# One block and a merged hand-over: self attention, cross attention and feed-forward in one float32 kernel

### What does this kernel compute?

```python
x = _layernorm(x + attn(x, Wq, bq, Wk, bk, Wv, bv, Wo, bo))             # causal softmax over 256 keys
x = _layernorm(x + xattn(x, ctx, ctx, Wq, bq, Wk, bk, Wv, bv, Wo, bo))  # the same, no mask
def _layer(x, wqkv, qs, ksc, wo, lg, lb, w1, b1, w2, b2):               # two of these
    q, k, v = split(shift_token(x) @ wqkv, 3)
    q, k = rotary_xpos(l2norm(q) * qs, l2norm(k) * ksc)
    x = x + local_attention(q, k, v) @ wo
    a, g = split((layernorm(shift_token(x)) * lg + lb) @ w1 + b1, 2)
    return x + (a * gelu(g)) @ w2 + b2
x = _layernorm(x + ffn(x))
```

### What was edited?

- Both setup and work stand in one block. The self weights come over two queues: Wq, Wk and Wv from SyncE, and x of the first sequence, Wo and the biases from ScalarE. The cross weights come on SyncE's queue behind the second part of x.
- TensorE lays out the self weights, then runs attention's steps to -1, with the first projection in them; the fold of the self biases and the transposes of the cross weights follow, and the fold of the cross biases comes behind step 0. What each first use needs is waited for there.
- The last steps of attention (from s = 15) and the first ones of the feed-forward are written out as one list of operations for each engine, in which the two are merged; feed-forward steps go on from b = 3 (VectorE from b = 1).
- The clearing of feed-forward buffers is in two parts. Writes to them that waited for the last normalised x now wait for attention's last transposed score (`scored`).
- GpSimd's preparation of the later weights, and one load of them, come three steps later.

```diff
-    def load(self, eng):
-        Wq, Wk, Wv, Wo, bq, bk, bv, bo = self.dram
-        for n, w in enumerate((Wq, Wk, Wv, Wo)):
+    def load_inputs(self, eng):
+        for n, w in enumerate(self.dram[0:3]):
             eng.dma_start(self.w_raw[:, n, :], w).then_inc(self.loaded, 16)
+
+    def load_rest(self, eng):
+        Wo, bq, bk, bv, bo = self.dram[3:8]
+        eng.dma_start(self.w_raw[:, 3, :], Wo).then_inc(self.loaded, 16)
...
             wT, source = attn[m // B].wT, (xT, xT if causal(m) else cT)
+            if m % B == 0:
+                eng.wait_ge(attn[m // B].spread_out, 1)
...
-            if b == 1:
-                late_loads()
-            elif b == 4:
+            if b == 7:
                 weights.load_hidden(eng, 1)
             if has(b - 3):
...
-
-
+        def clear_first():
+
+
+            attn_end.scored(eng)
+            eng.memset(v_tok[:, :, :, :, FD:FD + 1], 1.0).then_inc(pool_set, 1)
+            eng.wait_ge(pool_set, 1)
+            eng.memset(kT[:, :, :, 2, :], 0.0).then_inc(pool_set, 1)
+            eng.wait_ge(pool_set, 2)
+            eng.memset(v_back[64:128, :, 0, :, :], 0.0).then_inc(pool_set, 1)
+            eng.wait_ge(pool_set, 3)
+
+        def clear_rest():
             attn_end.over(eng)
-            clears = [(v_tok[:, :, :, :, FD:FD + 1], 1.0), (kT[:, :, :, 2, :], 0.0), (v_back[64:128, :, 0, :, :], 0.0),
-                      (hid[64:128, 2, :], 0.0),
-                      (weights.w2[0][64:128, 2, :], 0.0), (weights.w2[1][64:128, 2, :], 0.0)]
...
-            weights.split_later(eng, 3 * (b - 0) + 0)
+            weights.split_later(eng, 3 * (b - 3) + 0)
...
+def tensor_handover(a, f):
...
+    a.score_pair(15, 0)
+    a.project_out(13)
+    a.values(14, 2)
+    a.score_pair(15, 1)
+    a.values(14, 3)
+    a.score_pair(15, 2)
+    f.in_transposes(0)
+    a.max_transposes(15, 1)
+    a.score_pair(15, 3)
+    a.score_pair(15, 4)
+    a.out_transposes(14, 1)
+    f.project(0, 0)
+    a.score_pair(15, 5)
+    a.values(15, 0)
+    a.context_transposes(14)
+    f.in_transposes(1)
+    f.values_in(0, 0)
+    a.score_pair(15, 6)
+    a.values(15, 1)
+    a.score_pair(15, 7)
+    a.out_transposes(15, 0)
+    f.project(0, 1)
+    a.project_out(14)
+    a.values(15, 2)
+    a.values(15, 3)
+    f.values_in(0, 1)
+    a.out_transposes(15, 1)
+    f.values_in(1, 0)
+    a.context_transposes(15)
+    f.project(1, 0)
+    f.in_transposes(2)
+    a.project_out(15)
+    f.turn_over(0, "q", 0)
+    f.turn_over(0, "k", 0)
+    f.scores(0, 0)
+    f.turn_over(0, "k", 1)
+    f.project(1, 1)
+    f.turn_over(0, "q", 1)
+    f.scores(0, 1)
+    f.prob_transposes(0, 0)
+    f.turn_over(1, "q", 0)
+    f.values_in(1, 1)
+    f.scores(0, 2)
+    f.prob_transposes(0, 1)
+    f.turn_over(1, "k", 0)
+    f.project(2, 0)
+    f.values(0, 0)
+    f.values(0, 1)
+    f.scores(0, 3)
+    f.prob_transposes(0, 2)
+    f.out_transposes(0, 0)
+    f.scores(1, 0)
+    f.prob_transposes(0, 3)
+    f.in_transposes(3)
+    f.values(0, 2)
+    f.project(2, 1)
+    f.values(0, 3)
+    f.scores(1, 1)
+    f.turn_over(1, "q", 1)
...
+def scalar_handover(a, f):
...
+    a.roots(13)
+    f.high(0)
+    a.exps(15, 3)
+    a.exps(15, 4)
+    f.square(0, 0)
+    a.exps(15, 5)
+    a.evac_out(15, 0)
+    a.evac_context(14)
+    a.exps(15, 6)
+    a.evac_out(15, 1)
+    f.high(1)
+    a.exps(15, 7)
+    f.inverses(0, 0)
+    f.square(0, 1)
+    a.evac_out(15, 2)
+    a.evac_out(15, 3)
+    a.roots(14)
+    f.evac_values(0, 0)
+    f.evac_values(0, 1)
+    f.inverses(0, 1)
+    a.evac_context(15)
+    f.square(1, 0)
+    f.high(2)
+    f.evac_turned(0, "q", 0)
+    a.roots(15)
+    f.evac_turned(0, "k", 0)
...
+def vector_handover(a, f):
...
+    a.spread_maxima(15, 1)
+    a.statistics(13)
+    a.less_maxima(15, 1)
+    f.low(0)
+    a.normalize(14, 1)
+    f.turn_cos(0, 0)
+    f.sum_squares(0, 0)
+    f.turn_sin(0, 0)
+    f.low(1)
+    a.normalize(15, 0)
+    a.residual(14)
+    a.statistics(14)
+    f.turn_cos(0, 1)
+    f.sum_squares(0, 1)
+    f.turn_sin(0, 1)
+    a.normalize(15, 1)
+    a.residual(15)
+    a.statistics(15)
...
+def gpsimd_handover(a, f):
...
+    a.normed(13)
+    a.add_bias(14)
+    f.add_q(0, 0)
+    f.add_k(0, 0)
+    f.cap(0, 0)
+    f.clear_first()
+    f.scale_q(0, 0)
+    f.scale_k(0, 0)
+    a.normed(14)
+    a.add_bias(15)
+    f.add_k(0, 1)
+    f.cap(0, 1)
+    f.add_q(0, 1)
+    f.scale_k(0, 1)
+    f.scale_q(0, 1)
+    a.normed(15)
...
+                step, copy_values, late_loads, finish = ffn_sync(eng)
                 eng.dma_start(sh.ident[:, :], args["c_ident"]).then_inc(ident_loaded, 16)
-                attn[0].load(eng)
-                load_x(eng, 0)
+                attn[0].load_inputs(eng)
+                eng.dma_start(sh.ones_k[:, :], args["c_ones_k"]).then_inc(const_loaded, 16)
+                eng.dma_start(cm[:, 0, :], args["c_causal"]).then_inc(const_loaded, 16)
+                eng.dma_start(cm[:, 1, :], args["c_causal_T"]).then_inc(const_loaded, 16)
+                load_x(eng, 1)
+                attn[1].load_inputs(eng)
+                attn[1].load_rest(eng)
+                for part in (2, 3):
+                    load_x(eng, part)
+                for part in range(2):
+                    load_c(eng, part)
+                weights.load_early(eng)
...
+            @block.tensor
+            def _(eng):
+                a, f = attn_tensor(eng), ffn_tensor(eng)
+                eng.wait_ge(ident_loaded, 16)
+                attn[0].transpose(eng, sh)
+                for s in range(-3, HANDOVER):
+                    a.step(s)
+                    if s == -1:
+                        attn[0].fold(eng)
+                        attn[1].transpose(eng, sh)
+                    elif s == 0:
+                        attn[1].fold(eng)
+                tensor_handover(a, f)
+                for b in range(3, END):
+                    f.step(b)
...
+                load_x(eng, 0)
+                attn[0].load_rest(eng)
+                eng.preload_act_table_set("natural_log_exp_and_others")
+                a, f = attn_scalar(eng), ffn_scalar(eng)
...
+                a, f = attn_vector(eng), ffn_vector(eng)
                 eng.memset(sh.ones[:, :], 1.0).then_inc(ones_ready, 1)
                 eng.memset(sh.eps[:, :], EPS)
                 eng.wait_ge(ones_ready, 1)
                 attn[0].permute(eng)
                 attn[0].spread(eng, sh)
                 attn[0].add_fold(eng)
                 attn[1].permute(eng)
-                attn[1].spread(eng, sh)
-                attn[1].add_fold(eng)
...
+                for s in range(-3, HANDOVER):
+                    a.step(s)
+                    if s == 0:
+                        attn[1].spread(eng, sh)
+                        attn[1].add_fold(eng)
+                    elif s == M - 2:
+                        f.set_mask()
+                vector_handover(a, f)
+                for b in range(1, END):
+                    f.step(b)
```

More of the change, by code:

```diff
@@ L264, in bank_free, with scored @@
             eng.wait_ge(max_done, 8 * M)
-    end.over, end.bank_free = over, bank_free
+    def scored(eng):
+        eng.wait_ge(st_done, 8 * M)
+    end.over, end.scored, end.bank_free = over, scored, bank_free
     def gpsimd(eng):
@@ L270, in add_bias @@
             st, n = m // B, m % B
+            if n == 0:
+                eng.wait_ge(attn[st].ready, 1)
             if st == 0:
@@ L405, in score_pair @@
             if has(m):
+                if m == 0 and u == 0:
+                    eng.wait_ge(attn[1].ready, 1)
                 if u % 4 == 0:
@@ L410, in score_pair @@
                 if ahead == 0 and v == 0:
-                    eng.wait_ge(attn[1].ready, 1)
                     eng.wait_ge(sh.masks_set, 1)
+                if ahead == 0 and v == 1:
+                    eng.wait_ge(attn[0].ready, 1)
                 if v % 4 == 0:
@@ L533, in evac_expanded @@
             use = f"x{what}{gp}"
+            if m == 0 and what == "k":
+                eng.wait_ge(sh.const_loaded, 16 * sh.CONSTANTS)
             wait_bank(eng, filled_by=[(use, m)])
@@ L630, in step @@
                 evac_out(b - 1, 2)
-        return step
+        ops = Shared()
+        ops.step = step
+        ops.evac_context = evac_context
+        ops.evac_expanded = evac_expanded
+        ops.evac_out = evac_out
+        ops.evac_values = evac_values
+        ops.exps = exps
+        ops.roots = roots
+        return ops
     def vector(eng):
@@ L657, in spread_maxima @@
             hs = slice(8 * gp, 8 * gp + 8)
+            if m == 0 and gp == 0:
+                eng.wait_ge(sh.prepared, sh.PREPARED)
             eng.wait_ge(max_done, 8 * m + 4 * gp + 4)
@@ L1240, in step @@
                 add_k(b - 1, 1)
-            weights.split_later(eng, 3 * (b - 0) + 1)
+            weights.split_later(eng, 3 * (b - 3) + 1)
             if has(b - 1):
@@ L1249, in step @@
                 add_q(b, 0)
-            weights.split_later(eng, 3 * (b - 0) + 2)
```

(191 more changed lines are left out.)

128 lines of the change are left out of this document (86 added, 42 removed).

### What does the profiler show before the change?

The page is one execution under the profiler, slowest core; times in us unless marked ns, Lnnn a source line. Parts: engine busy times, 40 slices in busy tenths (PEclk is TensorE's granted clock), DMA queues, the critical chain, the costliest instruction groups (busy, mean ns, idle before and its releaser), DMA issues.

```text
span 648.3 us, 18293 instructions
## 1 busy us (share of the span) xinstructions
PE 592.0 (91%) x6866; PEld 450.9 (70%) x6866; DVE 481.8 (74%) x966; ACT 479.7 (74%) x1033; POOL 327.4 (51%) x413
## 2 busy tenths in 40 slices
PE   2889999999999999874899999999999999999865
PEld 1556777776666666543678888887888888887754
DVE  2277777778988888844688887887878787877554
ACT  0357777777888888762588889799797997969552
POOL 4023444444222222116997698666766666766240
PEclk9989999999999999987799999999999999999998
DMA  2700000000000100002111111011111011111011
GB/s 77 219 1 3 3 1 3 3 1 3 2 2 1 51 2 2 2 1 65 37 27 37 46 31 31 5 28 31 30 31 23 11 30 31 30 31 31 6 38 32
DMA packets 22034, 16.81 MB, mean 26 GB/s; under 512 B 9098, under 2 KB 19132, under 8 KB 21948
## 3 DMA queue, kind: packets, MB, share of 16 engines
q1 hardware_dynamic: 21222, 15.31, 9.3%
q10 hardware_dynamic: 726, 0.33, 0.2%
HBM read 7.15 MB, written 1.05 MB: 13 GB/s over the span
## 4 chain that ended last, share of the span: by engine, by line
PE 81%; ACT 7%; issue 4%; DVE 4%; DMA 1%; POOL 0%; POOLq 0%; SPq 0%; DVEq 0%; ACTq 0%
PE banks L1269 11%; PE banks L442 8%; PE banks L386 6%; PE banks L356 6%; PE banks L1354 5%; PE banks L1341 5%; PE banks L1302 5%; PE banks L1391 5%; PE banks L1373 4%; PE banks L1328 4%; PE banks L397 3%; PE banks L1410 3%; PE banks L344 2%; PE banks L1318 2%; PE banks L464 2%
## 5 line engine op out<-in xcount | busy, mean ns | idle before, releaser
L650 DVE TENSOR_REDUCE attn_negmax<-banks 128x4 f32<-128x1024 f32 (+1 forms) x128 | 136.8, 1085 | 23.0 <-PE banks L397 18.3
L568 ACT ACTIVATE attn_probs<-banks 128x1024 f32<-128x1024 f32 (+1 forms) x128 | 117.5, 918 | 18.9 <-PE banks L386 15.2
L1269 PE MATMUL banks<-ffn_wqkvS,ffn_hT 128*128 128x512 f32 x288 | 83.1, 427 | 8.1 <-DVE ffn_by_sin L1692 4.9
L295 POOL TENSOR_SCALAR_AFFINE_SELECT attn_probs<-attn_probs 128x512 f32<-128x512 f32 x64 | 40.8, 638 | 92.5 <-ACT attn_probs L568 92.5
L284 POOL TENSOR_SCALAR x_all<-attn_y,attn_mv,attn_rstd 128x128 f32<-128x128 f32 x32 | 25.2, 798 | 103.3 <-ACT attn_rstd L586 90.5
L1529 ACT ACTIVATE ffn_probs<-banks,ffn_negmax 128x128 f32<-128x128 f32 x256 | 73.1, 376 | 2.2 <-DVE ffn_negmax L1710 2.0
L386 PE MATMUL banks<-attn_qm,attn_ks 32*128 32x256 f32 (+1 forms) x512 | 62.6, 321 | 5.3 <-ACT attn_probs L568 2.8
L1269 PEld LDWEIGHTS banks<-ffn_wqkvS,ffn_hT 128*128 128x128 f32 x288 | 53.6, 199 | 18.7 <-issue 4.8
L442 PE MATMUL banks<-attn_probs,va 128*32 128x256 f32 (+1 forms) x1024 | 62.5, 362 | 3.4 <-issue 2.9
L375 PE MATMUL banks<-attn_ks,attn_qs 32*128 32x256 f32 (+1 forms) x512 | 62.9, 323 | 0.3 <-ACT attn_qs L538 0.3
L386 PEld LDWEIGHTS banks<-attn_qm,attn_ks 32*128 32x128 f32 x512 | 38.7, 185 | 30.1 <-issue 13.8
(11 more groups left out here) (180 smaller groups left out, 1552.9 us busy)
## 6 DMA issues: line engine op xcount, KB each, us to landing
ffn_v_back<-ffn_v SPq DMA_DIRECT2D x16, 260.0 KB, 3.3
ffn_v_back<-ffn_v SPq DMA_DIRECT2D x16, 130.0 KB, 3.1
ffn_wqkv<-in_L_ffn_wqkv_dram SPq DMA_DIRECT2D x2, 768.0 KB, 5.3
out_dram<-x_all SPq DMA_DIRECT2D x4, 256.0 KB, 2.3
h<-h SPq DMA_DIRECT2D x16, 63.5 KB
ctx_all<-in_ctx_dram SPq DMA_DIRECT2D x1, 768.0 KB, 7.0
x_all<-in_x_dram SPq DMA_DIRECT2D x1, 512.0 KB, 4.6
ffn_wo<-in_L_ffn_wo_dram SPq DMA_DIRECT2D x2, 256.0 KB
```

Of the source, the lines that this page charges most:

```text
L568: eng.activation(probs[:, u, :, :, q0:T], sh.banks[1][:, :].rearrange("p (b a q) -> p b a q", b=2, a=2)[:, :, :, q0:T], ACT.Exp, scale=SM_ ...
L650: eng.tensor_reduce(negmax[:, m % 2, t, 8 * gp:8 * gp + 8] .rearrange("p (a c b) -> p c b a", c=2, b=2)[:, jp, :, :], sh.banks[2 * (u % 2) ...
L1269: mm = eng.matmul(out, hT[:, v % 2, f, t * P:t * P + P], weights.wqkvS[v // B][:, e, column:column + INNER], start=(i == 0), stop=(i == 2))
```

### What were the times without the change?

| what | value |
|---|---|
| time of the profiled execution | 650.03 us |
| its span | 648.3 us |
| TensorE busy (PE) | 592.0 us, 91% |
| VectorE, ScalarE, GpSimd busy | 481.8, 479.7, 327.4 us |
| mean granted clock of TensorE | 0.975 |
| first instruction of the second block | 12.35 us |
| last exp of attention, start | 289.32 us |
| first feed-forward projection to its first scores (L1269 to L1318) | 300.23 to 316.60 us |

### Faster or slower?

New time over old: 0.9717, so faster.

The changed kernel takes 634.49 us, the median of 4 runs (632.76 to 634.92), against 652.23 us before (4 runs, 651.58 to 654.46). The ratio is 0.9717 with a 95% interval from 0.9687 to 0.9747: it is 2.8% faster.

What follows compares the result with a forecast made beforehand. The prediction took TensorE to bound the kernel for most of its length, except at the start and the hand-over. From 651.7 us it took 6 and 12.5 to reach 633.2, allowed for more waiting and forecast 634 us, range 626 to 642.

Steps and rivals of the forecast that it cites:

- The start: Setup up to the first expansion: projection near 9.1 us, expansion near 15 instead of 21.5; 6 us gained.
- The hand-over: From attention to feed-forward: projection near 282, some 18 us sooner, about 5 us lost again; 12 to 13 us gained.
- 5 us given back: At the hand-over: sharing ScalarE with the last exps and VectorE with the last normalisations, in-order queues waiting, costs about 5 us.
- the 21 us that could be had at most: From 280 to 325 us: TensorE's 30.94 busy us are about 24 at full clock, so 21 of 45 us bound the gain.
- The way to the other side: Hand-over list blocks ScalarE or VectorE behind an unready feed-forward operation: last attention batch slips 16 us, about 655 us; slower 0.02.
- the 0.8 us of more waiting: Whole kernel: allowance for a little more waiting, taking the sum of 633.2 us to the forecast 634.

### Why was the prediction right, and which of its terms were off?

**The main cause is the merged order at the hand-over.** With the order alone put back and all the rest of the change kept, the kernel took 647.4 us instead of 634.5, so the order is worth 13.0 us of the 17.7, given the new waits that came with it; the merged order with the old waits was not run. In the kernel before each engine finished attention before it began the feed-forward, and the two chains stood one behind the other: the last maximum at 279.0, the first feed-forward projection at 300.23. Now that projection starts at 279.76, and its chain through ScalarE, VectorE and GpSimd runs while attention's last exps, transposes and projections are done. From 280 to 325 us TensorE is busy for 39.37 us instead of 30.94.

- **What bounds the kernel.** The prediction said that TensorE bounds it but for the start and the hand-over, and that both could gain. That held: from 60 to 250 us TensorE is busy for 97 to 98% in both kernels, and from the third sequence to the last of attention the changed kernel's lead goes only from 3.50 to 3.68 us.
- **The start, predicted at 6 us.** The first expansion was to come near 15 us and came at 15.15, from 21.46. But the first projection was to start near 9.1 and started at 10.46. The load was seen 1.07 us sooner and not 1.4. VectorE's four small copies behind it took 0.32 to 0.35 us each instead of 0.17 to 0.20, which cost 0.6 us. GpSimd was casting the expander at the same time, up to 7.59, and in the kernel before it was done when the copies began. In two other traces of the old start one copy began at 7.32 and 7.35, during the casts, and took 0.33 and 0.31 us; the three behind it took 0.17 to 0.18. That the casts slow the copies fits this, though in two other traces of the new start the first copy took only 0.20 us beside them, and no run was made to test it. And the chain left out a step: x is transposed only behind the self weights' transposes, at 9.20, and its copy by ScalarE ended at 10.31, 0.3 us behind the weights' own copy. The timeline names a VectorE operation as what released the projection; that operation ended 0.08 us after the copy, but the projection waits for an earlier one of VectorE and for the copy. The start was sized too large: alone it gave 4.3 us (647.2 us against 651.6), 4.4 us with the old order and the new waits, and 5.6 us on top of the new hand-over (634.5 against 640.0). In the trace its 6.3 us at the first expansion were 3.5 us at the third sequence. The layout of the cross weights behind the first projection may have taken part of that: without it, the third sequence's high part came 0.2 to 1.5 us sooner than in three traces with it. Another part goes with TensorE's clock between 28 and 46 us, which stayed at half for 3 us in some executions and for 7 or 10 us in others.
- **The hand-over, predicted at 12.5 us.** The projection was to start near 282, 18 us sooner, with 5 us given back. It started at 279.76; less the start's lead at the hand-over, it came 16.8 us sooner and the first squares 18.1 us, and 13.2 us of that were left at the end. By medians, undoing the order cost 13.0 us, and the new hand-over with the old start gave 11.5. Some 5 us were given back, as forecast, but not in the first chain: with the start's 3.7 us counted in, the first squares came 21.8 us sooner, the second still 21.5 and the fourth 17.0. Between those two, from 288 to 304 us, attention's tail and the feed-forward share all engines: GpSimd is busy for 13.5 of the 14 us from 290 to 304, and TensorE waited 1.10 us at 294.25 for attention's last normalised context, which VectorE computed behind two of its feed-forward products. Which of these waits sets the pace was not tested. The Trainium skill says in "PSUM — Partial Sum Buffer", section "Engine vs sequencer instructions", that the queues of ScalarE, VectorE and GpSimd are strictly first in, first out, and that TensorE's matmuls start in program order. The runs agree: with the old order and the new, earlier waits the projection started at 296.07, behind attention's tail, although attention had passed its last maximum, and with it the banks, at 274.1.
- **The clock, counted in the 21 us that could be had at most.** The prediction left open how much of the gain was TensorE's clock. From 300 to 310 it was granted at 0.50 before and 1.00 now, which looks like a cause. It is mostly a consequence: with the old order and matmuls that only fill TensorE's idle time, the granted clock was 1.00 from 300 to 312 and the first projection took 1.65 us instead of 2.93, yet the median of ten executions was 651.2 us against 651.8; the interval (ratio 0.9953 to 1.0008) leaves the held clock at most some 3 us of the 17.7. Even the execution with a mean granted clock of 0.996 took 651.0 us, over 16 us more than the changed kernel at 0.982 to 0.987. The start of the feed-forward is a chain over four engines, and TensorE's share of it is short: the held clock brought the second squares 1.3 us closer to the first. In the profiled execution that was lost again to falls of the clock ahead of and behind the held stretch and to a wait for GpSimd. Within the merged order two executions with a fall of some 7 us at the hand-over needed some 2.6 us more for the passage than the one without.
- **The way to the other side.** A list that blocks an engine was to cost 16 us. No such wait is in the trace: from 280 to 292 us TensorE is busy for 11.8 of 12 us. From 292 to 300 us it is busy for 4.9 of 8, in waits of which the longest is 1.28 us, so lists do wait for one another there, but by 1 us at a time and not by a whole batch.

The sum came out at 633.2 and the forecast at 634 against 634.5 measured. That it lies within 0.5 us is in part luck: the start gave 4.3 to 5.6 us and not 6, the hand-over 11.5 to 13.2 us around its 12.5, and the 0.8 us of more waiting that were added at the end had no row behind them.

### What carries over to other kernels?

Where one phase ends and the next begins in a kernel with in-order engines, look for the first operation of the next phase whose inputs and banks are long there; if it stands behind the last phase's tail only by its place in the list, merge the lists. Size the gain by the distance between the two chains in the trace, less some 5 us of sharing here, and bound it by TensorE's missing work. Do not count a low granted clock as a gain of its own where the stretch is a chain over several engines, and read a gain at the start where the pipeline runs steadily, not at its first operation.

### What did the runs show of the hardware?

The granted clock of TensorE is not the same from one execution to another where the code is the same. Busy time from 36 to 46 us in three kernels whose start is that of before, though later parts differ: the kernel before, the one with the new hand-over and the old start, and the kernel before with unread matmuls that fill TensorE's idle time at the old hand-over:

```profile
core 0: us, PE busy (x) PEld busy (x) DVE busy (x) ACT busy (x) POOL busy (x), PEclk, DMA share, GB/s
36.00:46.00 10.00, 9.56 (x86) 7.10 (x88) 6.48 (x9) 7.34 (x12) 2.76 (x5) 0.85 0.01 2
```

```profile
core 0: us, PE busy (x) PEld busy (x) DVE busy (x) ACT busy (x) POOL busy (x), PEclk, DMA share, GB/s
36.00:46.00 10.00, 10.00 (x63) 7.76 (x64) 5.49 (x8) 5.29 (x8) 2.56 (x4) 0.50 0.01 2
```

```profile
core 0: us, PE busy (x) PEld busy (x) DVE busy (x) ACT busy (x) POOL busy (x), PEclk, DMA share, GB/s
36.00:46.00 10.00, 10.00 (x64) 7.76 (x65) 5.48 (x8) 5.36 (x9) 2.55 (x4) 0.50 0.01 2
```

In all three TensorE is idle from about 32 to past 34 us, and then the clock falls to 0.50, which is 1.2 GHz. In the first it is back at 1.00 near 39, in the others near 46, and these are some 2.9 us later from there to the hand-over (last high parts at 252.21, 255.07 and 255.09). So one profile of the start can be off by that much, and the execution that I predicted from is the one with the short fall: it took 650.03 us, where the median of 19 others is 651.8. Even between executions with like clocks the new start is not worth one number: 6.3 us with some 10 us at half the clock on both sides (last high part at 248.77 with the new start and the old hand-over, against 255.07 the other way round), and 4.75 us with some 3 us on both sides (247.46 with the new start and the old order, against 252.21 before). Why these differ stays open. The Trainium skill, in "TensorE: Matmul & The Clock Gate", section "What's actually happening", says of the clock's rise at the start of a kernel that its moment depends on where in the gate's own period the first matmul lands, and so varies from run to run. A later rise varies in these traces too, with 3 and 10 us at half the clock after like idle time; whether for the same reason no run shows.

In the first 28 us the granted clock reads 1.00, and yet TensorE's matmuls run as slowly as in a fall: the same 128x256 matmul of the kernel before takes 0.42 us there and 0.28 us later, and they start 0.21 us apart there and 0.12 us later. In these profiles the column tells of the falls, not of the first rise.

```profile
22.06 0.42 PE L356 MATMUL banks<-attn_hi,expander 128*128 128x256 f32 x1
22.27 0.41 PE L356 MATMUL banks<-attn_lo,expander 128*128 128x256 f32 x1
...
43.20 0.28 PE L356 MATMUL banks<-attn_hi,expander 128*128 128x256 f32 x1
43.32 0.28 PE L356 MATMUL banks<-attn_lo,expander 128*128 128x256 f32 x1
```

At the hand-over the same showed at a smaller price. The clock fell for some 7 us there in the profiled execution of the kernel with the new hand-over and the old start, and in that of the changed kernel without the layout of the cross weights, but not in that of the changed kernel. Those passages took 318.39 and 318.58 us against 315.86, so a fall of that length goes with about 2.6 us there.
